# Rows of the GAT tables as wide as the rows of h in the on-chip buffer

## The diff under test

The table's rows get 131 words instead of 130, as many as `m.h` has for each node; the tiles that the gathers fill get them too. The store then moves whole rows of `m.h`, and its two sides are written as one run for each partition. The gathers' code is the same, with the wider row.

```diff
-WIDE = D + 2
+WIDE = D + 3
...
             blocks = range(triple(low)[0], triple(high - 1)[-1] + 1)
-            sp.dma_start(self.table.rearrange("(p b) f -> p b f", p=LANES)[:, blocks[0]:blocks[-1] + 1, :],
-                         self.m.h[:, blocks[0]:blocks[-1] + 1, 0:WIDE]).then_inc(self.stored, 16)
+            sp.dma_start(self.table.rearrange("(p b) f -> p (b f)", p=LANES)[:, blocks[0] * WIDE:(blocks[-1] + 1) * WIDE],
+                         self.m.h[:, blocks[0]:blocks[-1] + 1, :].rearrange("p b f -> p (b f)")).then_inc(self.stored, 16)
         sp.wait_ge(self.stored, 16 * len(parts))
```

## The computation

```python
h = x @ W
al_s = h @ a_src
al_d = h @ a_dst
al_e = ea_full @ We @ a_edge
alpha = jax.nn.leaky_relu(al_s[s] + al_d[d] + al_e, 0.2)
amax = jax.ops.segment_max(alpha, d, num_segments=n)
ex = jnp.exp(alpha - amax[d])
denom = jax.ops.segment_sum(ex, d, num_segments=n)
coef = ex / (denom[d] + 1e-16)
out = jax.ops.segment_sum(h[s] * coef[:, None], d, num_segments=n)
return out + bias
```

## Where the time went without the edit

| | |
|---|---|
| time, median of 3 runs | 7805.75 us (7804.82 to 7807.84) |
| profiled execution | 7804.48 us, span 7803.0 us |
| PE busy | 5333.5 us (68%) |
| DVE busy | 5422.1 us (69%) |
| ACT busy | 2236.7 us (29%) |
| POOL busy | 5528.4 us (71%) |
| hardware queue q1 (all stores among it) | 19060 packets, 31.52 MB |
| software queue q0 (the gathers) | 198080 packets, 391.01 MB |
| table stores (L1768) | 15, 380.9 KB each for 12 and 63.5 KB for 3 |
| gathers from the tables (L591) | 2496, of 128 rows each |

### One profiled run, no edit

How to read it: one execution, slowest core, us unless ns; L and a number is a source line. 1 busy time by engine, 2 the same in 40 slices (tenths; PEclk the granted TensorE clock), 3 DMA queues, 4 the chain that set the end, 5 groups by cost and what they waited for, 6 DMA issues and landing times. The chain is left out here.

```text
span 7803.0 us, 155319 instructions
## 1 busy us (share of the span) xinstructions
PE 5333.5 (68%) x27545; PEld 4243.5 (54%) x27546; DVE 5422.1 (69%) x17374; ACT 2236.7 (29%) x9078; POOL 5528.4 (71%) x5788
## 2 busy tenths in 40 slices
PE   0399614444478888856666587777688888677776
PEld 0155313333344444555555476777587877576775
DVE  9999722222278888756666677777677777677776
ACT  1388600000021111222222233333333333333333
POOL 5777777777657777567777477777477776577774
PEclk9999855555578888889999778788677777688887
DMA  1000021111111111133333222222122222222221
GB/s 75 6 7 7 7 76 52 52 52 52 46 49 51 51 51 51 45 99 105 105 104 105 66 54 54 54 54 54 43 53 53 53 53 49 48 54 54 54 54 41
DMA packets 217622, 428.87 MB, mean 55 GB/s; under 512 B 96111, under 2 KB 121074, under 8 KB 216267
## 3 DMA queue, kind: packets, MB, share of 16 engines
q0 software_dynamic: 198080, 391.01, 18.9%
q1 hardware_dynamic: 19060, 31.52, 1.2%
q10 hardware_dynamic: 144, 3.41, 0.1%
HBM read 401.07 MB, written 24.49 MB: 55 GB/s over the span
## 5 line engine op out<-in xcount | busy, mean ns | idle before, releaser
L591 POOL DMA_INDIRECT gat_rows<-gat_table,gat_index x2496 | 2360.8, 946 | 978.5 <-issue 697.3
L591 POOL DMA_INDIRECT attention_rows<-attention_table,attention_index x832 | 788.9, 948 | 344.6 <-issue 253.4
L591 POOL DMA_INDIRECT equivariant_rows<-equivariant_table,equivariant_index x832 | 810.6, 974 | 307.9 <-issue 251.8
L591 POOL DMA_INDIRECT gin_rows<-in_x,gin_index x832 | 795.1, 956 | 267.6 <-issue 252.1
L653 PE MATMUL gat_sums<-gat_rows,gat_weighted 128*125 128x129 f32 x4992 | 952.1, 351 | 22.3 <-DVE gat_weighted L2156 11.4
L395 POOL DMA_INDIRECT edges_by_receiver<-record,index x781 | 763.4, 978 | 285.5 <-issue 237.6
L653 PE MATMUL gin_sums<-gin_rows,gin_onehot 128*125 128x128 f32 x1664 | 427.2, 437 | 759.4 <-DMA gin_rows<-in_x,gin_index 740.0
L2037 PE MATMUL gat_turned_bank<-ident,gat_other 128*125 128x128 f32 x2496 | 537.6, 348 | 595.2 <-DVE gat_other L2085 593.6
L653 PEld LDWEIGHTS gat_sums<-gat_rows,gat_weighted 128*125 128x125 f32 x4992 | 851.9, 255 | 97.2 <-DVE gat_weighted L2156 93.4
L653 PEld LDWEIGHTS gin_sums<-gin_rows,gin_onehot 128*125 128x125 f32 x1664 | 366.2, 324 | 820.2 <-DMA gin_rows<-in_x,gin_index 801.9
L2053 PEld LDWEIGHTS gat_terms_bank<-node_terms,gat_turned 125*128 125x128 f32 x4992 | 765.0, 233 | 0.0
(11 more groups left out here) (387 smaller groups left out, 10539.2 us busy)
## 6 DMA issues: line engine op xcount, KB each, us to landing
gat_rows<-gat_table,gat_index POOLq DMA_INDIRECT x2496
gin_rows<-in_x,gin_index POOLq DMA_INDIRECT x832, 2.5
equivariant_rows<-equivariant_table,equivariant_index POOLq DMA_INDIRECT x832, 2.5
attention_rows<-attention_table,attention_index POOLq DMA_INDIRECT x832
edges_by_receiver<-record,index POOLq DMA_INDIRECT x782, 2.1
records<-edges_by_receiver SPq DMA_DIRECT2D x1, 6400.0 KB, 19.2
gat_table<-h SPq DMA_DIRECT2D x12, 380.9 KB
edges_by_receiver<-records SPq DMA_DIRECT2D x1, 3328.0 KB, 20.9
```

Source lines behind the costliest of these rows:

```text
L591: pool.indirect_dma_start(out=rows[:, j, :], out_offset=None, in_=table, in_offset=bass.IndirectOffsetOnAxis(ap=index[:, j:j + 1], axis=0))\
```

## A guess before measuring

GpSimd's gathers were taken to pace the GAT stages, and the table store's drain to bound the end of each phase before them. Three times 5.2 us, 15.6, less a few tenths: 7805.75 - 15.2 = 7790.5 us, range 7785 to 7798.

## Timing with the edit

The kernel needs nearly the same time, 0.17% less.

The changed kernel took 7792.87 us (median of 22 runs, 7781.67 to 7796.03), the kernel before 7805.9 us beside it (22 runs, 7800.78 to 7813.15). The ratio is 0.9983 with a 95% interval of 0.9977 to 0.9989: 13.0 us less, between about 9 and 18.

A forecast was written before the change was run, and what follows sets the result against it.

The forecast's parts named there:

- The message stages should keep their length: Three GAT message stages: GpSimd sets the pace, four gathers per group at 947 ns; 0.8% more bytes should not lengthen them.
- The drain of the table lies on the path, three times: End of the phase before each GAT stage: nothing else under way while 1.625 MB drain at 85 GB/s, 19.1 us.
- Runs of 3144 B drain at 118 GB/s: Table store after the change: one run per partition, 1.6375 MB in 13.9 us instead of 19.1.
- 5.2 us are gained in each of three phases: Table stores before the three GAT stages: the shorter drain counts whole, 15.6 us in all.
- a few tenths for gaps between stores: Table stores: a few tenths of a us set against the 15.6 us gain, leaving 15.2.
- the copies into h feed the queue faster than it drains: Phase before a GAT stage: copies end at about 5556 us, landing at about 5567, so the whole 5.2 us counts.
- within 0.2%: Whole kernel: outcome that the time stays within 0.2% of the kernel before; chance 0.48, bound 7790.1 us.
- faster by over 0.2%: Whole kernel: outcome that the time falls below the bound of 7790.1 us; chance 0.48.
- The feared price of the wider rows: GAT stages: later-landing gathers or moved tiles cost 624 groups 50 ns each, 31 us, giving 7821 us; chance of slower 0.04.

## Looking back

### Why the prediction was right, and where a term was off

**The main cause, stated outright.** The kernel is 13.0 us faster (7805.9 to 7792.87, ratio 0.9983) because the table store at the end of each of three node phases drains faster: one packet of 3144 B for a partition's six rows instead of six of 520 B took the five transfer engines that serve it from 85 to 119 GB/s. The phase waits for that drain. By the two traces, the three phases lost 12.3 us from first store to next stage. With the wider rows kept and the gap between rows put back, the kernel took 7812.4 us beside 7809.7 for the kernel before (ratio 1.0004), so all of the gain hangs on the runs.

**The message stages should keep their length, since a gather still fetches 128 rows.** Right. A gather took 944 ns on average, against 946 (the prediction has 947), at 0.8% more bytes, and the kernel with wide rows and short runs was not measurably slower than before.

**The drain of the table lies on the path, three times: in SyncE's issuing of the stores and in its wait for the last.** Right. With the second and third table not stored at all, the next stage began 0.96 and 0.93 us after VectorE's last piece instead of 8.7 and 8.3, and the kernel took 16.5 us less than with long runs beside it. SyncE's wait for the landing grew from 4.9 to 9.4 us in the changed kernel, since its issuing had shrunk from 16.2 to 6.6: both are parts of the same drain.

**Runs of 3144 B drain at 118 GB/s, so that a table takes 13.9 us instead of 19.1.** Right as a rate: the estimate came from the stores of 4 and 8 KB a partition elsewhere in the kernel, and the steady part of the drain ran at 119. Both durations were too short. The whole drain took 14.7 us, since its first two microseconds are slow (some 200 ns a packet, then 130), and the one before took 19.7. The two errors, 0.8 and 0.6 us, nearly cancel in the difference, and that is luck: it came out as 5.0 us where 5.2 were predicted.

The Trainium skill, page "DMA: Bandwidth & Descriptors", section "Specifications", gives 512 B as the smallest transfer for line rate. The trace differs: packets of 520 B drained at 85 GB/s over five engines, 17 GB/s for one, and those of 3144 B at 119, 24 for one; the measurement decides. The same page of the Trainium skill, section "Why a DMA increments its semaphore by 16 and not by 1", says that a transfer is spread over the largest number of engines, up to 16, that divides the slowest dimension of both sides; worked out from that rule, it is five for 125 partitions. The trace agrees: with long runs the share is 0.32 of 16 engines, and with both lengths each store has five closing packets of 4 B.

**5.2 us are gained in each of three phases, less a few tenths for gaps between stores.** Right in two phases (21.9 to 16.9 and to 16.8, 5.1 us each), wrong in the first, which gained 2.1 us. This is the term that was mis-sized: 15.2 us were predicted, 12.3 are in the traces, and nearly all of the difference is the first phase. The step behind it was that the copies into h feed the queue faster than it drains. It was read from the second phase, where the third store follows the first after 3.3 us in the kernel before (3.7 in the changed one). In the first phase it follows after 6.8 us in both. At 85 GB/s that was soon enough, and the rate stayed at 84 to 85; at 119 the first two stores were ending by then. The gap itself would have cost some 0.4 us, an estimate: 1.8 us of transfer time are missing in the dip against five engines always busy, shared by the five. What costs is what follows: packets of 3144 B that took up to 263 ns instead of 130 with all five engines busy, and a tail in which two engines finished alone; the drain took 17.7 us instead of 14.7.

Holding the third store back in the other two phases brought the same picture there. Issued 6.3 and 6.9 us after the first, it cost 2.5 and 3.2 us a phase; issued after 7.5 and 8.0 us, 3.5 and 4.3 us. That shows that a late feed is enough to cause such a loss. No run fed the first phase sooner, so that its own loss has this cause is inferred from the same picture at the same delay, and the sizes do not line up: in one run the first phase's third store came after 7.8 us and the stage started after 18.3 us, sooner than the 19.9 with 6.8. Why the packets are slow after a late store, no run here shows. An empty queue is not the condition: the first phase's dip still has two to three packets under way at its thinnest, and with the third store at 6.3 us in the second phase, where 2.5 us were lost, it is never fewer than four.

**The time and the range.** 7790.5 us were predicted and 7792.87 measured, inside 7785 to 7798: 15.2 us of gain forecast, 13.0 measured. The gain of 0.17% falls in "within 0.2%", which had a chance of 0.48, as had "faster by over 0.2%". The feared price of the wider rows, 50 ns for each of 624 groups or 31 us, was not there: wide rows with short runs took 7812.4 us beside 7809.7.

### What to carry to other kernels

Where a phase ends by waiting for a store, count its packets: bytes over bytes a packet, and compare its rate with that of a store of long runs in the same trace. Here one spare word in each row of the destination, which closes the gap between rows, was cheaper than the gap (0.8% more bytes, 40% more rate). When a store becomes faster, look at each place where it is issued and ask whether the work that feeds it still keeps ahead; here the gain was whole in two phases and less than half in the other, where the feed was late. And do not judge by one profiled execution: here the one of the changed kernel is 11 us faster than the median of its own kernel.

### What the runs showed of the hardware

- Stores from 125 partitions ran on 5 of the 16 transfer engines: five closing packets a store with runs of 520 B and of 3144 B, and a share of 0.32 with the long ones (0.37 with the short ones).
- Rows that lie back to back on both sides are moved as one run for each partition, though the store's expression has three dimensions: 650 packets, as with the flattened expression; a gap of one word after each row makes it 3150.
- Long packets that start a drain are slow: some 200 ns in the first two microseconds, 130 after that, in every drain of 3144 B packets looked at. Packets of 520 B show nothing of the kind (34 ns at first, 37 later).
- A store issued while the one before it is ending loses more than the gap: 2.5 to 4.3 us a phase for a third store 6.3 to 8.0 us after the first, where the bytes behind it are worth 0.5 us at most (an estimate: 0.85 MB at 119 GB/s from its first packet on). The loss also came where at least four packets were under way throughout.
